# Layer 3 of a four-layer edge-message network: two products of VectorE as one, a copy on ScalarE

## What was changed

In layer 3 only:

- L1522 and L1526 become one product of 128 x 4 x 2 x 64 elements. It writes w0 times scalars and w1 times scalars into the message rows, the latter at the place of the first component of `out1a`. The buffer `TW` isn't used any more, nor the wait for N ahead of it.
- ScalarE's twelve scalings read that place of the message row, and write the components in the order 1, 2, 0, the last in place. (The order is new in all layers.) They wait for count 4 of D, which is `tw`, instead of 3.
- The wrap-around copy L1531 leaves VectorE. ScalarE does it, as the first operation of `edge_n`, and signals the new counter s_tw. VectorE waits for s_tw ahead of the first half of the cross product.
- The product of w2 and the vectors (L1543) moves ahead of that wait.
- The subtraction L1546 signals M itself; the wait for its end and the separate count L1548 go. VectorE's counted operations in a group are 10 instead of 13.

```diff
-ND, KT = 13, 3
+ND, KT, KW = (13, 13, 10, 13), 3, 4
...
+        MA = [m.rearrange("p (t f) -> p t f", t=G)[:, :, 0:192].rearrange("p t (a f) -> p t a f", a=2)[:, :, :, 0:64]
+              for m in MS[2]]
...
-                    eng.wait_ge(e.D, i * (8 * ND) + (u * ND + KT))
+                    if l == 2:
+
+                        eng.wait_ge(e.D, i * (8 * ND[l]) + (u * ND[l] + KW))
+                        eng.activation(tw[:, :, 3:5, :], tw[:, :, 0:2, :], ACT.Copy).then_inc(s_tw, 1)
+                    else:
+                        eng.wait_ge(e.D, i * (8 * ND[l]) + (u * ND[l] + KT))
                     for t in range(G):
-                        for c in range(3):
-                            m = eng.activation(m4[:, t, 96 + vb * c:160 + vb * c], TW[l][q][:, t, :], ACT.Copy,
+                        for c in (1, 2, 0):
+                            m = eng.activation(m4[:, t, 96 + vb * c:160 + vb * c],
+                                               m4[:, t, 96:160] if l == 2 else TW[l][q][:, t, :], ACT.Copy,
                                                scale=tb[:, t, y1 + c:y1 + c + 1])
...
                             eng.wait_ge(e.F2, i * 8 + (u + 1))
-                            eng.wait_ge(e.N, i * 8 + (u + 3))
-                            kt = op(eng.tensor_tensor(TW[l][q], W[:, :, 64:128], e0, ALU.mult))
-                            assert kt == KT
+                            mt = op(eng.tensor_tensor(MA[q], W[:, :, 0:128].rearrange("p t (a f) -> p t a f", a=2),
+                                                      e0.unsqueeze(2).to_broadcast([128, G, 2, 64]), ALU.mult))
+                            assert mt == KT
                             kw = op(eng.tensor_tensor(tw[:, :, 0:3, :], e1,
                                                       W[:, :, 192:224].unsqueeze(2).to_broadcast([128, G, 3, 32]), ALU.mult))
-                            op(eng.tensor_tensor(m4[:, :, 0:64], W[:, :, 0:64], e0, ALU.mult))
+                            assert kw == KW
                             j = bucket(i, u)
                             need(kp)
                             kq = op(eng.tensor_tensor(tq[q], tp[q][:, :, 0, :], tp[q][:, :, 1, :], ALU.add))
-                            need(kw)
-                            kx = op(eng.tensor_copy(tw[:, :, 3:5, :], tw[:, :, 0:2, :]))
                             need(kq)
                             kr = op(eng.tensor_tensor(tq[q], tq[q], tp[q][:, :, 2, :], ALU.add))
-                            need(kx)
+                            op(eng.tensor_tensor(mv[:, :, :, 64:96], e1,
+                                                 W[:, :, 128:160].unsqueeze(2).to_broadcast([128, G, 3, 32]), ALU.mult))
+                            eng.wait_ge(s_tw, i * 8 + (u + 1))
...
                             op(eng.tensor_tensor(m4[:, :, 64:96], W[:, :, 160:192], tq[q], ALU.mult))
-                            op(eng.tensor_tensor(mv[:, :, :, 64:96], e1,
-                                                 W[:, :, 128:160].unsqueeze(2).to_broadcast([128, G, 3, 32]), ALU.mult))
                             need(k2)
-                            op(eng.tensor_tensor(mv[:, :, :, 96:128], mv[:, :, :, 96:128], tx, ALU.subtract))
-                            need(done)
-                            eng.sem_inc(e.M, 1)
-                        assert done == ND, done
+                            eng.tensor_tensor(mv[:, :, :, 96:128], mv[:, :, :, 96:128], tx, ALU.subtract).then_inc(e.M, 1)
+                        assert done == ND[l], done
```

More of the change, by code:

```diff
@@ L277, in program @@
         s_rt, s_rc = sem("s_rt"), sem("s_rc")
+        s_tw = sem("s_tw")
         class Edge:
@@ L812, in tfeat @@
                     elif not isinstance(i, int):
-                        eng.wait_ge(e.D, i * (8 * ND) + (u + 1) * ND)
+                        eng.wait_ge(e.D, i * (8 * ND[l]) + (u + 1) * ND[l])
                     elif g == 0:
@@ L1473, in need @@
                         def need(k):
-                            eng.wait_ge(e.D, i * (8 * ND) + (u * ND + k))
+                            eng.wait_ge(e.D, i * (8 * ND[l]) + (u * ND[l] + k))
                         y1 = tb[:, :, yc + 1:yc + 4] if l != 2 else tb[:, :, yc:yc + 3]
```

## The program it belongs to

```python
w = jax.nn.relu(edge_feature @ W_fc1) @ W_fc2
w0, w1, w2, w3, w4 = jnp.split(w, [64, 128, 160, 192], axis=-1)
xs = s[dst]
xv = v[dst]
out0a = w0 * xs
out0b = w3 * (jnp.einsum('emi,ei->em', xv, sh1) * INV_SQRT3)
out1a = (w1 * xs)[:, :, None] * sh1[:, None, :]
out1b = w2[:, :, None] * xv
out1c = w4[:, :, None] * (jnp.cross(xv, sh1[:, None, :]) * INV_SQRT2)
tp = jnp.concatenate([out0a, out0b, out1a.reshape(E, -1), out1b.reshape(E, -1), out1c.reshape(E, -1)], axis=-1)
agg = jax.ops.segment_sum(tp, src, num_segments=N) / DENOM
```

## Baseline

| | us |
|---|---|
| median of 3 runs | 6171.2 (6168.77 to 6172.07) |
| profiled execution, own time | 6174.38 |
| its span, first to last instruction | 6172.6 |
| PE busy | 4864.8 (79%) |
| DVE busy | 4749.5 (77%) |
| POOL busy | 4277.7 (69%) |
| ACT busy | 3638.6 (59%) |

### Profiler output for the unedited kernel

The page is one execution under the profiler, slowest core; times in us unless marked ns, Lnnn a source line. Parts: engine busy times, 40 slices in busy tenths (PEclk is TensorE's granted clock), DMA queues, the critical chain, the costliest instruction groups (busy, mean ns, idle before and its releaser), DMA issues.

```text
span 6172.6 us, 144969 instructions
## 1 busy us (share of the span) xinstructions
PE 4864.8 (79%) x37237; PEld 4236.5 (69%) x37237; DVE 4749.5 (77%) x14413; ACT 3638.6 (59%) x12787; POOL 4277.7 (69%) x4257
## 2 busy tenths in 40 slices
PE   0067778877784888888889799999999778888886
PEld 0037777777784777777777588777787657777775
DVE  8936777777774777777776399999999469999996
ACT  0026666666652666666665366666666457777774
POOL 1277777777767777777776677777777147777772
PEclk9999999999997999999999799999999879999998
DMA  3433333333333333333333333333333223333332
GB/s 114 156 70 73 75 75 75 75 76 75 75 72 74 74 75 75 75 75 75 74 75 76 97 79 79 78 79 79 79 79 71 61 72 83 82 83 82 81 78 59
DMA packets 599780, 487.85 MB, mean 79 GB/s; under 512 B 303546, under 2 KB 527161, under 8 KB 599421
## 3 DMA queue, kind: packets, MB, share of 16 engines
q0 software_dynamic: 189328, 317.19, 20.5%
q1 hardware_dynamic: 383286, 151.79, 10.3%
q10 hardware_dynamic: 27063, 17.73, 0.9%
HBM read 410.36 MB, written 75.56 MB: 79 GB/s over the span
## 4 chain that ended last, share of the span: by engine, by line
POOL 25%; issue 25%; DVE 21%; PE 14%; DMA 8%; DVEq 3%; ACT 1%; SPq 1%; POOLq 0%; ACTq 0%
POOL WK L654 12%; PE PS L879 8%; POOL TB L569 7%; POOL ACC L654 6%; DMA WK<-HT,WK 3%; PE PS L862 3%; DVE WK L1480 3%; DVEq L1448 2%; DMA WK<-PB 2%; DVE WK L1538 2%; DVE WK L1543 2%; DVE WK L1546 2%; DVE ACC L1131 1%; DVE ACC L1180 1%; DMA ACC<-HT,WK 1%
## 5 line engine op out<-in xcount | busy, mean ns | idle before, releaser
L1066 ACT ACTIVATE WK<-WK 128x64 f32<-128x64 f32 x9984 | 2471.2, 334 | 738.3 <-DVE WK L1493 373.8
L879 PE MATMUL PS<-WK 128*128 128x123 f32 (+1 forms) x21632 | 2730.0, 286 | 193.7 <-issue 193.7
L879 PEld LDWEIGHTS PS<-WK 128*128 128x128 f32 (+1 forms) x21632 | 2614.5, 199 | 354.5 <-issue 354.4
L654 POOL DMA_INDIRECT WK<-HT,WK x2080 | 2107.2, 1013 | 693.5 <-issue 618.7
L569 POOL DMA_INDIRECT TB<-WK x782 | 772.3, 988 | 354.6 <-issue 255.7
L654 POOL DMA_INDIRECT ACC<-HT,WK x832 | 797.9, 959 | 254.8 <-issue 243.1
L862 PE MATMUL PS<-F,WK 100*128 100x192 f32 x3360 | 662.0, 341 | 25.5 <-DVE WK L1511 24.4
L1047 ACT ACTIVATE WK<-PS 100x512 f32<-100x512 f32 x420 | 246.8, 588 | 690.2 <-PE PS L845 683.3
L867 PE MATMUL PS<-F,WK 64*128 64x224 f32 (+1 forms) x3360 | 417.4, 368 | 239.0 <-ACT WK L1050 213.1
L862 PEld LDWEIGHTS PS<-F,WK 100*128 100x128 f32 x3360 | 543.7, 192 | 84.9 <-DVE WK L1511 60.8
L654 POOL DMA_INDIRECT WOA<-HT,WK x416 | 500.6, 1203 | 128.8 <-issue 126.1
(11 more groups left out here) (229 smaller groups left out, 6537.1 us busy)
## 6 DMA issues: line engine op xcount, KB each, us to landing
WK<-TA SPq DMA_DIRECT2D x636, 72.0 KB
WK<-HT,WK POOLq DMA_INDIRECT x2080
WK<-TB SPq DMA_DIRECT2D x212, 144.0 KB
WK<-in_ea SPq DMA_DIRECT2D x23, 612.0 KB
TA<-WK POOLq DMA_DIRECT2D x23, 612.0 KB, 4.7
ACC<-HT,WK POOLq DMA_INDIRECT x832
WK<-in_eb SPq DMA_DIRECT2D x400, 32.0 KB
TB<-WK POOLq DMA_INDIRECT x782, 2.2
```

What stands on the lines that cost most here:

```text
L654: eng.indirect_dma_start(out=GB[l][u % 4][:, t, :], out_offset=None, in_=HT[:, :], in_offset=bass.IndirectOffsetOnAxis(ap=idx[:, t, vc:vc ...
L879: m = eng.matmul(psA[q][0:ch, k * BN:(k + 1) * BN], ms[:, t, k * ch:(k + 1) * ch], OH[q][:, t, :], start=(t == 0), stop=(t == G - 1))
L1066: m = eng.activation(m4[:, t, 96 + vb * c:160 + vb * c], TW[l][q][:, t, :], ACT.Copy, scale=tb[:, t, y1 + c:y1 + c + 1])
```

## Measured

Change in run time: -0.54%.

The changed kernel takes **6137.6 us** (median of 4, 6133.2 to 6141.0) where the kernel before takes 6171.6 in the same comparison: a ratio of 0.9946, with a 95% interval of 0.9933 to 0.9958. The forecast was 6137, range 6131 to 6158. The profiled execution has a span of 6138.0, 34.6 us under the one before.

A forecast was written before the change was run, and what follows sets the result against it. VectorE bounds layer 3's edge loop at 12.04 us a pair; once relieved, TensorE's 11.69 holds. Over 98 pairs this saves 34.7 us, taken as 34 after a later start: 6171.2 becomes 6137, range 6131 to 6158.

The forecast's parts named there:

- TensorE's floor: Layer 3's edge loop: TensorE's own pace is 11.69 us per pair of 512-edge groups, against VectorE's 12.04.
- The sum: Layer 3 loop: 1180.35 - 98 x 11.69 = 34.7 us saved; with 1.1 lost at the start, taken as 34.
- VectorE alone at 5.44: VectorE's need in us per group after saving 0.07 (merged product), 0.15 (copy) and 0.34 (signal) from 6.00.
- The merged product's 0.07: VectorE, layer 3: one product of 512 elements at 0.60 us replaces two at 0.67, saving 0.07 a group.
- locks to VectorE's pace: GpSimd's gathers, held by VectorE's two-SBUF-input operations, follow its 6.00 us group; afterwards they need 5.8 or less.
- The rival with a pace of GpSimd's own: GpSimd's four gathers need 6.0 us a group themselves: no change, 6171 us, or a fraction of the gain; 10%.
- The forecast of no change: GpSimd: if tensor_tensor doesn't hold descriptor generation, the 1.29 us are the gathers' own and the time stays 6171 us.
- The copy on ScalarE at 0.39: ScalarE, ahead of the twelve scalings: the moved copy costs 0.39 us a group, ends 0.28 and 0.66.
- The chain: From even-group L1480 over ScalarE and TensorE to the next even L1480: 11.32 us, 10.20 before, 0.37 under 11.69.
- The slower rival: ScalarE's chain becomes the bound at the even group's L867; slower from 0.72 us excess, 6207 us in one case; 6%.
- Cover of the new wait, 0.47: VectorE's s_tw wait: the copy ends 2.80 us into the group, VectorE arrives at 3.27, so 0.47 us spare.
- the gap stays: TensorE, even group: the 0.51 us wait for ScalarE's L1050, which starts only after L849, remains.

The follow-up runs named there:

- two parts: Changed kernel with the old wait for the subtraction's end and separate count of M, so merged product and copy move only: 6138.1 us, ratio 0.9946.
- less VectorE work: Changed kernel without the dot product's two adds on VectorE in layer 3: 6132.6 us, ratio 0.9937.
- the run with 0.96 more in it: Changed kernel with four more 64-element scalings on ScalarE per layer 3 group, between the copy and the twelve: 6185.8 us, ratio 1.0027.
- the run with the maximum on the kernel before: Kernel before with the wrap-around copy L1531 written on VectorE as a maximum of the values with themselves: 6189.3 us, ratio 1.0029.

## Afterwards

### Why the prediction was right, and where it wasn't

- **TensorE's floor as the number to keep**: right. 11.69 us in 103 of 103 pairs, the same in the runs with the signal alone, with two parts, and with less VectorE work. The floor was in the trace of before, in the five pairs in which TensorE was catching up.
- **The sum**: 34.7 less 1.1 at the start was forecast as 34; measured 34.6 in the span. The start cost 0.4. That the median came out within 1 us of 6137 is partly luck, since single executions of the changed kernel lie between 6133 and 6141; the 11.69 us a pair is the firmer agreement.
- **VectorE alone at 5.44**: measured 5.51 (3530.82 to 3536.33, the first two starts of L1489, with nothing to wait for). The signal was worth 0.33 (L1553 to L1460 0.47 in place of 0.80) for 0.34, the copy 0.14 for 0.15 (L1538 to L1540 is 0.33), the merged product starts 0.60 before its successor, as forecast. Some 0.04 are in distances a hundredth or two longer each. Nothing of it shows in the time, since 5.51 is under 5.845. VectorE's idle time a group came out at 0.26 where 0.40 was forecast: 5.845 less 5.51 would leave 0.33, and the rest lies in short holds by gathers (L1489 to its successor is 0.82 to 0.84 in place of 0.77 in a quarter of the groups) and at the loop's turns.
- **The merged product's 0.07 as VectorE's saving**: the price is right, the step "VectorE sets the pace" isn't quite. In the kernel before VectorE and GpSimd set it together. Alone, the merged product brings nothing; it is worth 0.07 only where the copy is gone or isn't held.
- **GpSimd "locks to VectorE's pace"**: right in its result. The mean gather fell from 1.20 to 0.98 us, and GpSimd now waits for TensorE. But I had only half of it: gathers held by two-input operations. That the copy is held by the gathers in return stood in the earlier trace rows, as 0.35 us for 256 elements, and I took it for the copy's length. The rival with a pace of GpSimd's own falls, since GpSimd gets faster with the change. The Trainium skill (SBUF — State Buffer, section Who interferes with whom) says that a VectorE operation with two SBUF inputs and a GpSimd instruction that reads SBUF contend, and that whoever comes first blocks the other. The gathers of 1.29 us that begin just behind such an operation agree. The forecast of no change that the prediction worked out from the same section's inference (`tensor_tensor` leaves descriptor generation alone) is refuted. Which part of a gather is held, its reading of the row numbers or the descriptors, no run here shows. The Trainium skill's rule in that section that a copy in a two-port mode and a GpSimd operation shut each other out fits in the one direction that the rows show, the copy held by the gather. It speaks of the whole instruction, and there the traces differ: a hold by a two-input operation ends some 0.13 us before that operation does, a maximum that starts in the middle of a gather isn't held, and a copy that starts 0.39 to 0.54 us into one isn't either.
- **The copy on ScalarE at 0.39**: 0.32 to the next start (4311.81 to 4312.13). The chain is 11.25, not 11.32, and the run with 0.96 more in it gave 12.19. The slower rival was well priced; its condition wasn't met.
- **Cover of the new wait, 0.47**: the copy ends at 4312.23, L1544 starts at 4312.69, so 0.46.
- **The forecast that the order of the sums and filters on TensorE is a fixed gap** ("the gap stays") was right for this change, and it is what an exchange of two lines can fill. The gap was 0.51 us, and the pair became 0.58 shorter.

### What to carry to other kernels

When two engines are near their limit, look for a stretch in which the second one is catching up: its pace there is the floor for every saving on the first, and the parts of a change don't add up beyond it. A saving on an engine off the floor, or ahead of an operation that another engine holds, is worth nothing by itself. Once an engine is at the floor, its own waits are worth looking at first: exchanging two independent pieces of work in TensorE's order brought more here (58 us on the changed kernel) than the whole change (34), and nothing on the kernel before, where TensorE wasn't the bound. And where an operation of one shape has two durations in a trace, look at what runs beside it: here the longer one was held.

### What the runs showed of the hardware

- A `tensor_copy` of 128 x 256 float32 in SBUF on VectorE lasts 0.29 us with no gather beside it. If it begins 0.58 to 0.73 us into a gather (counted from 0.95 us before the gather's end), it lasts 0.34 to 0.48 and ends 0.10 to 0.13 after the gather's end (kernel before, merged product alone, signal alone, exchange on the kernel before). Eight copies of the run with the merged product alone, which began 0.39 to 0.54 after a gather's start, took 0.28 to 0.29. The same shape as a maximum lasts 0.41 to 0.42 with or without a gather.
- An indirect gather of 128 rows takes 0.95 us of GpSimd. If it begins within a VectorE operation with two SBUF inputs it takes longer by what is left of that operation less some 0.13 us: 0.34 more behind one of 384 elements (0.55 us) that began 0.08 before it, 0.30 more behind the selection matrix of 492 elements (0.72 us) that began 0.29 before it. Beside operations with one input in PSUM it stays at 0.95 (4314.44 in the earlier trace rows).
- If a gather and such a two-input operation begin within 0.01 us of each other, VectorE's operation can be the one that is held, and by little: in the run with the maximum on the kernel before, in all 96 such groups, L1535 to its successor is 0.50 to 0.52 in place of 0.46 to 0.48, and the gather takes 0.94 to 0.96.
- Two engines that hold each other can keep a common period, here 6.00 to 6.01 us in 150 of the 176 groups between 3600 and 4660 us of the kernel before (6.13 to 6.14 where the loop turns), although neither shows idle time in a wait for the other.
